# Second cross attention of a two-layer perceiver kernel: the last key's values as a four-row block diagonal

## The chip, the cores and the metric

The kernel runs on one core of one Trainium2 chip. The metric is the device time of one launch in microseconds; the number compared is the median over runs. TensorE, VectorE, ScalarE, GpSimd and SyncE appear in the profile as PE (matmuls) and PEld (weight loads), DVE, ACT, POOL and SP.

## The reference, cut to what matters

The program is two layers of cross attention, self attention and a feed-forward part on x of 32 batches x 32 tokens x 512 features. Each layer's cross attention reads a context of 257 keys per batch. The part in question is the cross attention of the second layer (16 heads of 32 features):

```python
q = (Q @ wq.T).reshape(b, s, HEADS, DIM_K).transpose(0, 2, 1, 3)
k = (K @ wk.T).reshape(b, n_k, HEADS, DIM_K).transpose(0, 2, 1, 3)
v = (V @ wv.T).reshape(b, n_k, HEADS, DIM_K).transpose(0, 2, 1, 3)
scores = jnp.einsum('bhsd,bhtd->bhst', q, k) * inv_sqrt_dk
scores = jnp.where(mask, scores, jnp.float32(-1000000000.0))
weights = jax.nn.softmax(scores, axis=-1)
out = jnp.einsum('bhst,bhtd->bhsd', weights, v)
out = out.transpose(0, 2, 1, 3).reshape(b, s, d)
return out @ wo_w.T + wo_b
```

With n_k = 257, a batch has two full blocks of 128 keys and one key more. That last key is the subject of the change.

## The kernel before, in words

All engines run programs written out by hand, joined by semaphores. A plan (`plan`, class `Jobs`) lists every result that TensorE leaves in PSUM in order, with its bank and the engine that drains it; `ready` counts TensorE's results, `act_drained` and `dve_drained` the drains. Dense products are done as three products of split operands (`split_product`, lines 775 to 777: high x high, high x low, low x high), and matmuls on plain f32 operands show as two instructions each in the trace; transposes show as one.

The second cross attention is a loop over 32 batches. In turn `b`, TensorE does, in this order:

- keys of batch b (`k4`, 48 products 128x256 wide), values of its first 128 keys (`v4 b 0`, 12 products 128x512);
- for batch v = b - 1: eight 128x128 transposes of the softmax weights in `S4` (`p4`, line 1120) and four transposes of the last key's weights (`l4`, line 1125), each of one column of 128 partitions into one row of 128;
- values of the second 128 keys of batch b (`v4 b 1`, 12 products), then the scores of batch b (`s4`, line 1135, 16 small products on 32x32 pieces of the array);
- for batch v: the attention output (`o4`). For each of four head blocks `hb`, eight products with 32-column weights over the two full key blocks (line 1151: two blocks x four heads `hl`, each head writing its own 32 partitions), then four products for the last key (line 1153: weights one row x 32 columns from `vrow`, moving one row x 32 from `pl4`).

VectorE applies mask, maximum, sum and normalisation to `S4` (lines 2088 to 2097), ScalarE does the exponentials (L1512), casts the context (L1482, from buffer `CT4` to `CTh`), copies the transposed weights to SBUF (L1504 to `PT4`, L1506 to `pl4`) and drains `o4` (L1508). The last keys of all 32 batches are projected once before the loop (`kl`, `vl`); the values lie in `VL`, one partition per batch. SyncE's queue loads per turn the context of batch b into one of two `CT4` buffers and one row of `VL` into `vrow` (an SBUF to SBUF copy of 2 KB, two buffers); in turns 2 to 24 it also stores a zero tile `Z` to a DRAM buffer of the last stage. In turn 1 it waits until `VL` is written and the transposes `t5` are done, since `vrow` lies over the buffer `XN` that they read.

The first cross attention (whose source lines near 880 to 910 aren't part of the change) already treats its last key in another form: line 894 transposes 128 partitions x 4 columns at once, and line 908 multiplies with weights of four rows x 128 columns, after products on 32-column weights (line 903).

Of the kernel before, what the change touches and what calls it, by code (L numbers as in the profile page):

```python
# [11 lines left out]
F32 = mybir.dt.float32  # L12
# [5 lines left out]
P = 128  # L18
D = 512
C = D // P  # L20
BATCH, SEQ = 32, 32
# [5 lines left out]
KEYS = 257  # L27
KT = 2
HEADS, DK = 16, 32
HG = 4  # L30
# [4 lines left out]
NC4 = 2  # L35
NVR = 2
# [281 lines left out]
    return J  # L318


def build(nc, x, ctx, ctx_t, ctx_last, mask, units, vecs, rows, scalars, small, small2, jbd, con, dis, xs_dram, ys_dram, out):
    J = plan()

    with ExitStack() as stack:
# [3 lines left out]
        def sem(name):  # L328
            return stack.enter_context(nc.semaphore(name))
# [74 lines left out]
        ident = cst[:, 0:P]  # L404
# [23 lines left out]
        ready = sem("ready")  # L428
        act_drained = sem("act_drained")
# [2 lines left out]
        w_full = [sem(f"w_full{i}") for i in range(NW6)]  # L432
        zero_made = sem("zero_made")
        zeroed = sem("zeroed")
        dis_in = sem("dis_in")
        sel_ready = sem("sel_ready")
        idx_ready = sem("idx_ready")
# [26 lines left out]
        vrow_in = [sem(f"vrow_in{i}") for i in range(NVR)]  # L464
# [54 lines left out]
        def banks(key, n=1):  # L519
            b = J.bank[key]  # L520
            return PS[:, b, :] if n == 1 else PS[:, b:b + n, :]
# [35 lines left out]
        KTb, Vb, CT4, S4, PT4 = take[0:2], take[2:4], take[4:6], take[6:8], take[8:10]  # L557
# [4 lines left out]
        VL = sc[:, 512:1024]  # L562
        pl4 = sc[:, 1024:2048].rearrange("p (n d) -> p n d", n=2)
        vrow = XN
        Z = pool_area[:, 4 * 4096 - D:]
# [47 lines left out]
        def _(sp):  # L613
# [68 lines left out]
            for i in range(CT_EARLY, BATCH + CT_EARLY + 3):  # L682
# [4 lines left out]
                b = i - CT_EARLY - 2  # L687
# [15 lines left out]
            for b in range(BATCH):  # L703
                if b >= NC4:
                    sp.wait_ge(ct_split, b - NC4 + 2)
                sp.dma_start(CT4[b % NC4], ctx_t[b, :, :, 0:KT * P]).then_inc(ctx4_in[b % NC4], 16)
                if b == 1:
                    sp.wait_ge(act_drained, J.drain["vl",][1])
                    sp.wait_ge(ready, J.ready["t5", T - 1])
                if b >= 1:  # L710
                    v = b - 1
                    if v >= NVR:
                        sp.wait_ge(ready, J.ready["o4", v - NVR])
                    sp.dma_start(vrow[0:1, v % NVR, :], VL[v:v + 1, :]).then_inc(vrow_in[v % NVR], 16)
                if b == NC4:
                    sp.wait_ge(zero_made, 1)
                if NC4 <= b < NC4 + NT:
                    sp.dma_start(xs_dram[b - NC4], Z).then_inc(zeroed, 16)
            v = BATCH - 1
            sp.wait_ge(ready, J.ready["o4", v - NVR])  # L720
            sp.dma_start(vrow[0:1, v % NVR, :], VL[v:v + 1, :]).then_inc(vrow_in[v % NVR], 16)
            for u in range(28, TILE0):
                load_unit(u)
                if u == 29:
# [38 lines left out]
        def _(pe):  # L763
# [110 lines left out]
            for t in range(T + 1):  # L874
                if t < T:
                    wait(("qk", t // TG, C - 1))
                    wait_banks(("s", t))
                    for j in range(PB):
                        b = t * PB + j
                        pe.wait_ge(ctx_t_in[b % NCT], 16 * (b // NCT + 1))  # L880
                        for c in range(C):
                            mm = nc.tensor.matmul(banks(("s", t))[j * SEQ:(j + 1) * SEQ, 0:KEYS],  # L882
                                                  QK[:, c, b * SEQ:(b + 1) * SEQ], CT[b % NCT][:, c, 0:KEYS],
                                                  start=(c == 0), stop=(c == C - 1))
                        mm.then_inc(s_batch if j < PB - 1 else ready, 1)
                if t >= 1:
                    v = t - 1
                    pe.wait_ge(prob_ready, prob["s", v])
                    wait_banks(("pt", v))
                    bk = banks(("pt", v))  # L890
# [6 lines left out]
                    bk = banks(("u", v))  # L897
# [203 lines left out]
            for b in range(BATCH + 1):  # L1101
                if b < BATCH:
                    pe.wait_ge(ct_split, b + 2)
                    ct = CTh[:, b % NC4, :, :], CTl[:, b % NC4, :, :]
                    wait_banks(("k4", b))
                    bk = keys_of(b)
                    for m in range(C):
                        for c in range(C):
                            mm = split_product(bk[:, m, :], cut(wk, slice(None), c, slice(m * P, (m + 1) * P)),
                                               cut(ct, slice(None), c, slice(None)), c == 0, c == C - 1)  # L1110
                    mm.then_inc(ready, 1)
                    context_values(b, ct, 0)
                if b >= 1:
                    v = b - 1
                    pe.wait_ge(prob_ready, prob["s4", v])
                    wait_banks(("p4", v))
                    bk = banks(("p4", v), 2)
                    for k in range(KT):
                        for hl in range(HG):
                            mm = nc.tensor.transpose(bk[:, k, hl * P:(hl + 1) * P], S4[v % 2][:, hl, k * P:(k + 1) * P], ident)  # L1120
                    mm.then_inc(ready, 1)
                    wait_banks(("l4", v))
                    bk = banks(("l4", v))
                    for hl in range(HG):
                        mm = nc.tensor.transpose(bk[0:1, hl * P:(hl + 1) * P], S4[v % 2][:, hl, KT * P:KEYS], ident)
                    mm.then_inc(ready, 1)
                if b < BATCH:
                    context_values(b, ct, 1)
                    wait(("k4", b))
                    wait_banks(("s4", b))  # L1130
                    bk = banks(("s4", b), 4)
                    for hb in range(C):
                        for hl in range(HG):
                            hs = slice(hl * DK, (hl + 1) * DK)
                            mm = nc.tensor.matmul(bk[hb * SEQ:(hb + 1) * SEQ, hl, 0:KEYS], A0[hs, hb, b * SEQ:(b + 1) * SEQ],  # L1135
                                                  KTb[b % 2][hs, hb, :], start=True, stop=True)
                    mm.then_inc(ready, 1)
                if b >= 1:
                    wait(("l4", v))
                    wait(("v4", v, 1))  # L1140
                    pe.wait_ge(vrow_in[v % NVR], 16 * (v // NVR + 1))
                    wait_banks(("o4", v))
                    bk = banks(("o4", v))
                    for hb in range(C):
                        for k in range(KT + 1):
                            for hl in range(HG):
                                out_ = bk[hl * DK:(hl + 1) * DK, hb * SEQ:(hb + 1) * SEQ]
                                hs = slice((hb * HG + hl) * DK, (hb * HG + hl + 1) * DK)
                                ps = slice((hl * C + hb) * SEQ, (hl * C + hb + 1) * SEQ)
                                if k < KT:  # L1150
                                    nc.tensor.matmul(out_, Vb[v % 2][:, k, hs], PT4[v % 2][:, k, ps], start=(k == 0), stop=False)  # L1151
                                else:
                                    mm = nc.tensor.matmul(out_, vrow[0:1, v % NVR, hs], pl4[0:1, v % 2, ps], start=False, stop=True)  # L1153
                    mm.then_inc(ready, 1)


# [116 lines left out]
        def _(act):  # L1273
# [105 lines left out]
            for t in range(T + 1):  # L1379
# [4 lines left out]
                if t >= 1:  # L1384
                    v = t - 1
# [104 lines left out]
            for b in range(BATCH + 1):  # L1490
                if b + 1 < BATCH:
                    high_context(b + 1)
                if b < BATCH:
                    act.wait_ge(ready, J.ready["k4", b])
                    step(nc.scalar.copy(KTb[b % 2][:, :, KT * P], KL[:, :, b]))
                    nc.scalar.copy(KTb[b % 2][:, :, 0:KT * P], keys_of(b)).then_inc(act_drained, 1)
                if b == BATCH - 1:
                    next_after("3.k")
                if b == BATCH:
                    next_after("3.v")  # L1500
                if b >= 1:
                    v = b - 1
                    act.wait_ge(ready, J.ready["p4", v])
                    nc.scalar.copy(PT4[v % 2], banks(("p4", v), 2)).then_inc(act_drained, 1)  # L1504
                    act.wait_ge(ready, J.ready["l4", v])
                    nc.scalar.copy(pl4[0:1, v % 2, :], banks(("l4", v))[0:1, :]).then_inc(act_drained, 1)  # L1506
                    act.wait_ge(ready, J.ready["o4", v])
                    nc.scalar.copy(T1h[:, :, v * SEQ:(v + 1) * SEQ], banks(("o4", v))[:, 0:P].rearrange("p (h q) -> p h q", h=C)).then_inc(high, 1)  # L1508
                if b < BATCH:
                    act.wait_ge(bias_ready, soft["s4", b])  # L1510
                    for hb in range(C):
                        ins = nc.scalar.activation(S4[b % 2][:, hb, :], S4[b % 2][:, hb, :], ACT.Exp, bias=tiny[:, 7 + b % 2, hb:hb + 1],  # L1512
                                                   accum_out=tiny[:, 9 + b % 2, hb:hb + 1])
                        if hb == C - 1:
                            ins.then_inc(exp_ready, 1)
                        else:
                            step(ins)
# [762 lines left out]
```

## Time and profile before

| | |
|---|---|
| median of 3 runs | 1834.05 us (1823.58 to 1836.29) |
| the profiled execution's own time | 1833.97 us |
| its span, first to last instruction | 1832.2 us |
| PE busy | 1648.9 us, 90% |
| PEld busy | 1324.9 us, 72% |
| DVE busy | 941.8 us, 51% |
| ACT busy | 646.2 us, 35% |
| POOL busy | 139.8 us, 8% |
| mean granted TensorE clock | 0.953 |

A busy share says how long an engine had something in flight, not that it set the time. Matmuls are pipelined: one's listed duration overlaps those of its neighbours, so what one costs is read from the distance between starts. The granted clock is given as a share of 2.4 GHz.

### The profile page before, as it was taken

The page shows a single profiled execution, that of the slowest core. Times are in us where ns is not written, and L with a number is a line of the kernel's source. Part 1 is how long each engine was busy: PE and PEld are TensorE (multiplying, and loading weights), DVE is VectorE, ACT ScalarE, POOL GpSimd, SP SyncE. Part 2 cuts the span into 40 slices and gives each one's busy share as a digit, 9 for nine tenths or more (in the row PEclk, how much of TensorE's full clock was granted, in tenths as well). Part 3 has the DMA queues.
Part 4 walks back from the last instruction along what each step waited for, and adds up shares of the span by engine and source line. Part 5 has one row for each costly group of instructions (what it writes and reads, how often), then busy time and mean ns, then how long its engine had stood idle before and what let it go on. Part 6 is the DMA issues. An engine that isn't in the chain of part 4 may idle for free.

```text
span 1832.2 us, 37869 instructions
## 1 busy us (share of the span) xinstructions
PE 1648.9 (90%) x16852; PEld 1324.9 (72%) x16852; DVE 941.8 (51%) x1370; ACT 646.2 (35%) x1138; POOL 139.8 (8%) x144
## 2 busy tenths in 40 slices
PE   4988789999888999988999999999989888778887
PEld 3733677887666788877888888888777666666765
DVE  4331774336336465563555555555551465566765
ACT  2212053234434321123333333333325112366761
POOL 1200520001000000030000000000021000300003
PEclk9999899999889899999999999999989899999999
DMA  5198001111100111111111111111111000589884
GB/s 206 59 372 323 3 24 52 46 47 52 47 25 4 47 47 46 52 55 46 54 53 54 54 54 54 54 42 36 44 37 47 30 4 2 195 301 326 298 296 155
DMA packets 60129, 171.43 MB, mean 94 GB/s; under 512 B 6432, under 2 KB 23328, under 8 KB 49600
## 3 DMA queue, kind: packets, MB, share of 16 engines
q1 hardware_dynamic: 57408, 160.62, 25.3%
q0 software_dynamic: 2560, 8.39, 1.4%
q8 instruction: 134, 2.20, 0.5%
q14 instruction: 27, 0.22, 0.0%
HBM read 150.57 MB, written 18.35 MB: 92 GB/s over the span
## 4 chain that ended last, share of the span: by engine, by line
PE 72%; DVE 10%; issue 6%; ACT 5%; DMA 5%; POOL 2%; SPq 1%; POOLq 0%; DVEq 0%; ACTq 0%
PE PS L775 20%; PE PS L777 19%; PE PS L776 19%; DMA pool_area<-xs_dram 3%; PE PS L1151 2%; PE PS L1006 2%; PE PS L1120 2%; PE PS L882 1%; PE PS L903 1%; DVE Wl L1727 1%; PE PS L1153 1%; DVE bns L1662 1%; PE PS L1135 1%; ACT Wh L1290 1%; ACT SCP L1324 1%
## 5 line engine op out<-in xcount | busy, mean ns | idle before, releaser
L775 PE MATMUL PS<-T1h,Wh 128*128 128x512 f32 x512 | 208.6, 408 | 23.6 <-DVE T1l L1740 11.7
L776 PE MATMUL PS<-T1l,Wh 128*128 128x512 f32 x512 | 205.7, 402 | 0.0
L777 PE MATMUL PS<-T1h,Wl 128*128 128x512 f32 x512 | 205.6, 402 | 0.0
L1727 DVE TENSOR_TENSOR Wl<-W,Wh 128x2048 fp32r<-128x2048 f32 x58 | 132.8, 2291 | 109.8 <-ACT Wh L1290 109.8
L1290 ACT CAST Wh<-W 128x2048 fp32r<-128x2048 f32 x58 | 110.7, 1910 | 121.9 <-PE PS L777 110.9
L1600 POOL TENSOR_TENSOR rs<-ve,half 128x1 f32<-128x1 f32 (+1 forms) x64 | 46.8, 731 | 1386.3 <-DVE ve L1677 1060.3
L775 PE MATMUL PS<-CTh,Wh 128*128 128x256 f32 x512 | 148.0, 289 | 0.6 <-ACT SCP L1488 0.6
L776 PE MATMUL PS<-CTl,Wh 128*128 128x256 f32 x512 | 144.6, 282 | 0.0
L777 PE MATMUL PS<-CTh,Wl 128*128 128x256 f32 x512 | 144.5, 282 | 0.0
L775 PEld LDWEIGHTS PS<-T1h,Wh 128*128 128x128 f32 x512 | 100.5, 196 | 46.6 <-DVE T1l L1740 12.8
L2083 DVE COPY pool_area<-PS 128x512 f32<-128x512 f32 x64 | 44.3, 691 | 165.7 <-PE PS L777 165.7
L775 PE MATMUL PS<-Wh,B1h 128*128 128x512 f32 x320 | 126.6, 395 | 0.0
L777 PE MATMUL PS<-Wh,B1l 128*128 128x512 f32 x320 | 124.7, 390 | 0.0
L776 PE MATMUL PS<-Wl,B1h 128*128 128x512 f32 x320 | 124.6, 389 | 0.0
L777 PEld LDWEIGHTS PS<-T1h,Wl 128*128 128x128 f32 x512 | 100.0, 195 | 21.9
L776 PEld LDWEIGHTS PS<-T1l,Wh 128*128 128x128 f32 x512 | 100.6, 196 | 20.9
L775 PE MATMUL PS<-Wh,CTh 128*128 128x512 f32 x256 | 103.4, 404 | 0.0
L777 PE MATMUL PS<-Wh,CTl 128*128 128x512 f32 x256 | 100.2, 391 | 0.0
L776 PE MATMUL PS<-Wl,CTh 128*128 128x512 f32 x256 | 100.1, 391 | 0.0
L775 PEld LDWEIGHTS PS<-CTh,Wh 128*128 128x128 f32 x512 | 97.7, 191 | 2.3 <-issue 1.0
L776 PEld LDWEIGHTS PS<-CTl,Wh 128*128 128x128 f32 x512 | 97.9, 191 | 0.0
L777 PEld LDWEIGHTS PS<-CTh,Wl 128*128 128x128 f32 x512 | 97.9, 191 | 0.0
(319 smaller groups left out, 3365.2 us busy)
## 6 DMA issues: line engine op xcount, KB each, us to landing
W<-units_dram SPq DMA_DIRECT2D x58, 1024.0 KB, 5.1
pool_area<-units_dram SPq DMA_DIRECT2D x23, 1024.0 KB, 6.5
pool_area<-ctx_t_dram SPq DMA_DIRECT2D x32, 512.0 KB, 4.0
T1f<-ctx_dram SPq DMA_DIRECT2D x25, 512.0 KB, 6.6
H<-ctx_t_dram SPq DMA_DIRECT2D x15, 516.0 KB, 7.9
T1f<-ctx_t_dram SPq DMA_DIRECT2D x12, 516.0 KB, 7.8
xs_dram<-pool_area SPq DMA_DIRECT2D x23, 256.0 KB, 2.3
pool_area<-xs_dram SPq DMA_DIRECT2D x23, 256.0 KB, 5.5
```

Source lines behind the costliest of these rows:

```text
L775: nc.tensor.matmul(out_, a[0], b[0], start=first, stop=False)
L776: nc.tensor.matmul(out_, a[0], b[1], start=False, stop=False)
L777: return nc.tensor.matmul(out_, a[1], b[0], start=False, stop=last)
L882: mm = nc.tensor.matmul(banks(("s", t))[j * SEQ:(j + 1) * SEQ, 0:KEYS], QK[:, c, b * SEQ:(b + 1) * SEQ], CT[b % NCT][:, c, 0:KEYS], start= ...
L903: mm = nc.tensor.matmul(bk[j * SEQ:(j + 1) * SEQ, :], PT1[:, v % 2, k * P + j * SEQ:k * P + (j + 1) * SEQ], CK[b % NCK][:, k, :], start=(k ...
L1006: mm = nc.tensor.matmul(bk[js, hl, hb * SEQ:(hb + 1) * SEQ], a_, k[hs, hb, ts], start=(i == 0), stop=(i == len(pairs) - 1))
L1120: mm = nc.tensor.transpose(bk[:, k, hl * P:(hl + 1) * P], S4[v % 2][:, hl, k * P:(k + 1) * P], ident)
L1151: nc.tensor.matmul(out_, Vb[v % 2][:, k, hs], PT4[v % 2][:, k, ps], start=(k == 0), stop=False)
L1290: nc.scalar.copy(high_w(u), raw(u)).then_inc(w_high, 1)
L1600: nc.gpsimd.tensor_tensor(rs[:, t, 0:n], ve[:, t, 0:n], half[:, 0:n], ALU.pow).then_inc(power_ready, 1)
L1727: nc.vector.tensor_tensor(low_w(u), raw(u), high_w(u).bitcast(F32), ALU.subtract).then_inc(w_split, 1)
L2083: nc.vector.tensor_copy(Vb[b % 2][:, k, :], banks(("v4", b, k))).then_inc(dve_drained, 1)
```

## The change

The values of the last key are laid out in a new DRAM buffer `vd_dram` of 32 x 4 x 512, as a block diagonal: for each batch and each head block, row `hl` holds the 32 values of head `hl` in its own 32 columns and zeros elsewhere. SyncE fills it once, in turn 1: a store of the zero tile to the whole buffer (256 KB), a wait for it, four stores of strided 128-byte pieces from `VL`, and a wait for them. Per turn, `vrow` is then four rows of 2 KB read from that buffer. The four one-column transposes of `l4` become one of four columns, the copy to `pl4` is 4x128 in place of 1x512, and for each head block one product of 4x128 weights and 4x32 moving takes the place of four of 1x32 and 1x32: four of them per batch in place of sixteen.

```diff
@@ SyncE's queue, turn b == 1
                     sp.wait_ge(act_drained, J.drain["vl",][1])
                     sp.wait_ge(ready, J.ready["t5", T - 1])
+                    sp.wait_ge(zero_made, 1)
+                    sp.dma_start(vd_dram.rearrange("b l d -> (b l) d"), Z).then_inc(vd_zeroed, 16)
+                    sp.wait_ge(vd_zeroed, 16)
+                    for hl in range(HG):
+                        sp.dma_start(vd_dram[:, hl, :].rearrange("b (h l d) -> b h l d", l=HG, d=DK)[:, :, hl, :],
+                                     VL[0:BATCH, :].rearrange("b (h l d) -> b h l d", l=HG, d=DK)[:, :, hl, :]).then_inc(vd_in, 16)
+                    sp.wait_ge(vd_in, 16 * HG)
                 if b >= 1:
                     v = b - 1
                     if v >= NVR:
                         sp.wait_ge(ready, J.ready["o4", v - NVR])
-                    sp.dma_start(vrow[0:1, v % NVR, :], VL[v:v + 1, :]).then_inc(vrow_in[v % NVR], 16)
-                if b == NC4:
-                    sp.wait_ge(zero_made, 1)
+                    sp.dma_start(vrow[0:HG, v % NVR, :], vd_dram[v]).then_inc(vrow_in[v % NVR], 16)
@@ TensorE, l4
-                    for hl in range(HG):
-                        mm = nc.tensor.transpose(bk[0:1, hl * P:(hl + 1) * P], S4[v % 2][:, hl, KT * P:KEYS], ident)
-                    mm.then_inc(ready, 1)
+                    nc.tensor.transpose(bk[0:HG, 0:P], S4[v % 2][:, :, KT * P], ident).then_inc(ready, 1)
@@ TensorE, o4
                     for hb in range(C):
-                        for k in range(KT + 1):
+                        for k in range(KT):
                             for hl in range(HG):
...
-                                if k < KT:
-                                    nc.tensor.matmul(out_, Vb[v % 2][:, k, hs], PT4[v % 2][:, k, ps], start=(k == 0), stop=False)
-                                else:
-                                    mm = nc.tensor.matmul(out_, vrow[0:1, v % NVR, hs], pl4[0:1, v % 2, ps], start=False, stop=True)
+                                nc.tensor.matmul(out_, Vb[v % 2][:, k, hs], PT4[v % 2][:, k, ps], start=(k == 0), stop=False,
+                                                 skip_group_check=True)
+                        mm = nc.tensor.matmul(bk[:, hb * SEQ:(hb + 1) * SEQ], vrow[0:HG, v % NVR, hb * P:(hb + 1) * P],
+                                              pl4[0:HG, v % 2, hb * SEQ:(hb + 1) * SEQ], start=False, stop=True, skip_group_check=True)
@@ ScalarE
-                    nc.scalar.copy(pl4[0:1, v % 2, :], banks(("l4", v))[0:1, :]).then_inc(act_drained, 1)
+                    nc.scalar.copy(pl4[0:HG, v % 2, 0:P], banks(("l4", v))[0:HG, 0:P]).then_inc(act_drained, 1)
```

## Rows read from the trace of the kernel before

**Rows 1.** Windows, batch loop: busy of PE, PEld, DVE, ACT, POOL, clock, DMA share, GB/s.

```profile
880.00:1320.00 440.00, 440.00 (x6140) 377.51 (x6109) 229.82 (x289) 170.87 (x406) 0.00 (x0) 1.00 0.17 49
```

**Rows 2.** Chain that ended last, two turns: start, length, what.

```profile
997.76 0.87 PE PS L1120 x8
1013.02 0.87 PE PS L1120 x8
```

**Rows 3.** Timeline of one turn: the transposes of `p4` and `l4`.

```profile
1012.63 1.02 PEld L1120 LDWEIGHTS PS<-cst,pool_area 128*128 128x128 f32 x8
1013.62 0.41 PEld L1125 LDWEIGHTS PS<-cst,pool_area 128*1 128x1 f32 x4
1014.05 0.19 PEld L775 LDWEIGHTS PS<-Wh,CTh 128*128 128x128 f32 x1
```

**Rows 4.** Groups by shape, whole trace: busy us, mean ns of one.

```profile
L1125 PE MATMUL PS<-cst,pool_area 128*1 128x128 f32 x128 | 19.7, 277 | 0.0
L894 PE MATMUL PS<-cst,PL 128*4 128x128 f32 x8 | 2.2, 273 | 0.0
```

**Rows 5.** Timeline, weight loads of `o4`'s last head block.

```profile
1019.06 0.22 PEld L1151 LDWEIGHTS PS<-pool_area 128*32 128x32 f32 x16
1019.32 0.15 PEld L1153 LDWEIGHTS PS<-SCP,XN 1*32 1x32 f32 x8
1019.51 0.19 PEld L775 LDWEIGHTS PS<-CTh,Wh 128*128 128x128 f32 x1
```

**Rows 6.** Timeline of the first cross attention: four-row weights between 32-column ones.

```profile
104.62 0.29 PEld L908 LDWEIGHTS PS<-H,pool_area 4*128 4x128 f32 x2 [1.41 <-issue]
105.67 0.79 PEld L882 LDWEIGHTS PS<-H,pool_area 128*32 128x32 f32 x5 [0.76 <-issue]
```

**Rows 7.** Views of lines 1153 and 908: load ns min/median/max, first and last start.

```profile
L1153 PEld LDWEIGHTS PS<-SCP,XN x1024: 101/104/149, 865.4 to 1338.5; 1*32 1x32 f32 x171
L908 PEld LDWEIGHTS PS<-H,pool_area x8: 181/182/184, 104.6 to 170.9; 4*128 4x128 f32 x8
```

**Rows 8.** Timeline: f32 products, full-width weights, 56 or fewer moving columns.

```profile
1566.41 1.64 PEld L1225 LDWEIGHTS PS<-tiny,jb 128*128 128x128 f32 x14
1567.97 1.87 PEld L1228 LDWEIGHTS PS<-tiny,jb 128*128 128x128 f32 x16
```

**Rows 9.** Timeline: four transposes with weights of 32x128, before the loop.

```profile
838.70 0.32 PEld L1091 LDWEIGHTS PS<-cst,pool_area 32*128 32x128 f32 x4 [0.37 <-issue]
```

**Rows 10.** Timeline: the work of DVE and ACT around the products of one turn.

```profile
1009.00 1.23 DVE L2097 TENSOR_TENSOR pool_area<-pool_area,tiny 128x1028 f32<-128x1028 f32 x1
1014.84 0.57 ACT L1506 COPY SCP<-PS 1x512 f32<-1x512 f32 x1
1017.67 0.35 PE L1151 MATMUL PS<-pool_area 128*32 128x32 f32 x16
```

**Rows 11.** Timeline at the loop's start: SP's queue, ACT's third context cast, POOL's memset.

```profile
803.10 0.52 POOL L1625 MEMSET pool_area<- 128x512 f32 x1
...
839.41 0.62 SPq L714 DMA_DIRECT2D XN<-SCP  x1
840.08 0.59 SPq L706 DMA_DIRECT2D pool_area<-ctx_t_dram  x1
840.71 1.50 SPq L714 DMA_DIRECT2D XN<-SCP  x1
...
857.95 1.03 ACT L1482 CAST CTh<-pool_area 128x1024 fp32r<-128x1024 f32 x1
```

**Rows 12.** DMA issues: count, KB each, median us from issue to landing.

```profile
pool_area<-ctx_t_dram SPq DMA_DIRECT2D x32, 512.0 KB, 4.0
xs_dram<-pool_area SPq DMA_DIRECT2D x23, 256.0 KB, 2.3
ys_dram<-pool_area SPq DMA_DIRECT2D x23, 256.0 KB, 5.7
XN<-SCP SPq DMA_DIRECT2D x32, 2.0 KB, 1.9
```

More of the change, by code:

```diff
@@ L318, in plan, with build @@
     return J
-def build(nc, x, ctx, ctx_t, ctx_last, mask, units, vecs, rows, scalars, small, small2, jbd, con, dis, xs_dram, ys_dram, out):
+def build(nc, x, ctx, ctx_t, ctx_last, mask, units, vecs, rows, scalars, small, small2, jbd, con, dis, xs_dram, ys_dram, vd_dram, out):
     J = plan()
@@ L434, in build @@
         zeroed = sem("zeroed")
+        vd_zeroed = sem("vd_zeroed")
+        vd_in = sem("vd_in")
         dis_in = sem("dis_in")
@@ L720, in _ @@
             sp.wait_ge(ready, J.ready["o4", v - NVR])
-            sp.dma_start(vrow[0:1, v % NVR, :], VL[v:v + 1, :]).then_inc(vrow_in[v % NVR], 16)
+            sp.dma_start(vrow[0:HG, v % NVR, :], vd_dram[v]).then_inc(vrow_in[v % NVR], 16)
             for u in range(28, TILE0):
@@ L2275 @@
     args += [nc.dram_tensor(k, (NT, P, D), F32, kind="Internal").ap() for k in ("xs_dram", "ys_dram")]
+    args.append(nc.dram_tensor("vd_dram", (BATCH, HG, D), F32, kind="Internal").ap())
     args.append(nc.dram_tensor("out_dram", (T, P, D), F32, kind="ExternalOutput").ap())
```

## The prediction

> **What bounds the kernel now.** I read the windows first, to see who is busy where the change acts. In the steady part of the batch loop TensorE is busy for 440 of 440 us at a granted clock of 1.00 (the 2.4 GHz level), VectorE for 230, ScalarE for 171 [rows 1]. The chain that ended last repeats TensorE's transposes every 15.26 us [rows 2], which is one turn. So what TensorE gains or loses in a turn counts whole, 32 times over, as long as nothing else comes late. Then the timeline of one turn, for the two places that change: `l4` [rows 3] and `o4` [rows 5]. A group's listed duration says little about its cost, because loads and matmuls overlap; what a group costs is the distance from its first weight load to that of the next group.
>
> **Transposes.** The four of `l4` take 1014.05 - 1013.62 = 0.43 us, 0.108 each [rows 3]. One with four columns in place of one is in this trace too (L894), with 273 ns against 277 [rows 4]: the columns of weights don't matter here, so it costs what one costs, 0.11. Saved: 3 x 0.108 = 0.32 us a turn. I see no other end: they are queued back to back and TensorE waits for nothing there.
>
> **Products.** A head block of `o4` has 16 instructions on 32-column weights (L1151, 1019.06 to 1019.32, 0.26 us) and then 8 for the last key (L1153, 1019.32 to 1019.51, 0.19 us) [rows 5]. The first stay. The second are cheap because the four heads lie side by side on the array: all eight loads last 0.15 us together and one lasts 0.104 [rows 7], so the last begins 0.046 us after the first. What remains, 0.19 - 0.046 = 0.144 us, is the last load, its matmul and the wait until the other kind of weights may follow.
>
> The new product is two instructions (f32) with weights of 4 x 128. The trace has that very load: L908, whose two loads last 0.29 us together and 0.182 each [rows 6, 7]. The second begins 0.108 us after the first, and each is 0.182 - 0.104 = 0.078 us longer than one of 32 columns. Four rows in place of 128 buy nothing. That it is the load and not the matmul that sets the pace for few moving columns is seen at L1225: 14 instructions in 1567.97 - 1566.41 = 1.56 us, 0.111 each [rows 8]. So a head block's last key costs 0.108 + 0.144 + 0.078 = 0.33 us in place of 0.19: 0.14 more, 0.56 a turn.
>
> Ends for this term, since no row shows a 4 x 128 product of 32 columns between 32-column ones. Low: at the pace of four transposes on 32 x 128 weights, 0.32 / 4 = 0.08 us each [rows 9], the second load begins at 0.08 and the remainder is the plain 0.144: 0.224, that is 0.034 more, 0.14 a turn. High: the full-width product has to let all four heads' sums land first, and the heads after it have to let it land, a second remainder of 0.144: 0.47, 0.28 more, 1.14 a turn. I take 0.33, because L908 is the same shape of weights, entered from 32-column weights and left to them: its loads were not early (TensorE's loader idle 1.41 us before them) and the next load came after its matmuls [rows 6].
>
> **Who hides what.** Around the products, nothing else becomes late. The softmax of a batch ends at 1009.00 + 1.23 = 1010.23, its transposes begin at 1012.63, 2.4 us later [rows 3, 10]; a longer `o4` lies between scores and transposes and moves both alike at worst. The copies for `o4` end at 1014.84 + 0.57 = 1015.41, the products begin at 1017.67, 2.26 us later [rows 10]; the new copy of 128 columns in place of 512 is shorter still, and what it saves lies in that slack. Only in the last turn, with no other batch's work between, does TensorE wait for that copy: less than 0.57 us gained, once, against four dearer head blocks, so I count nothing.
>
> **SyncE's queue.** In turn 1 the fill, four strided stores and two waits go ahead of the first `vrow` row and of everything behind it: the context of batch 2, the next row, the zero stores. Before, the context of batch 2 was issued at 840.08, and ScalarE casts it at 857.95 [rows 11]. Now, from 839.41: the fill lands after 2.3 us like other stores of the same zero tile, four stores are issued in 4 x 0.6, they land 1.9 to 5.7 us later (the copies of 2 KB, and stores under load), the row is issued in 0.6 [rows 11, 12]. That is 7.2 to 11 us; the context then lands 4.0 us later, between 850.6 and 854.4, and has 3.5 us or more left before 857.95. The worst from these rows: the fill 5.7, each issue 1.50, the landing 5.7: 18.9 us, and the context at 862.3, 4.4 us late, once. I take nothing. The row for batch 0 is needed later than that cast, since the cast is ahead of the copies for `o4` on ScalarE. The wait for the zero tile costs nothing even a turn earlier: its memset ended at 803.62 [rows 11]. Later rows of `vrow` come from DRAM, 8 KB instead of 2, issued two turns (30.5 us) before use; even the 4.0 us of a context load is hidden [rows 2, 12].
>
> **Sum.** Per turn + 0.56 - 0.32 = + 0.24 us; by 32 turns + 7.7 us. The profiled execution took 1833.97 us, of which 1832.2 are its span, and lies 0.1 from the median of 1834.05. 1834 + 8 = 1842 us. By the ends of the product's cost: 32 x (0.14 - 0.32) = - 6, that is 1828, and 32 x (1.14 - 0.32) = + 26, that is 1860.
>
> **Rivals.**
> *Faster, by the count of instructions.* If an instruction has a price of its own whatever its width, 0.19 / 8 = 0.024 us by L1153, two in place of eight save 0.143 a head block, 0.57 a turn, with the transposes 0.89: 32 x 0.89 = 28 us, 1805 us. For it: the products of one row and 32 columns are tiny, so their pace must come from something other than the sums. Against it: the 16 of L1151 come at 0.26 / 16 = 0.016 each, below that price, and full-width loads at 0.111 [rows 5, 8]. It decides if the new pair takes 0.05 us from its first load to the next group. The Trainium skill, page "TensorE: Matmul & The Clock Gate", section "Wait — 56ns, not 53.3ns?", gives such a floor of about 25 ns between starts however few the columns; L1153 looks like it, L1151 falls below it.
> *Faster, by loads that go ahead.* If the first wide load runs while the last 32-column matmuls drain, 0.108 goes from each head block: 0.22, about what the low end has, 1828 us. Against it: the loader's idle time before L908. The same page, section "The mechanism", says that the weight loads may be pulled ahead of matmuls in flight when they go to other rows of the array; here the rows overlap, and L908 agrees that they aren't.
> *Slower, by a second drain.* The high end above: a full-width product joins sums that four heads write separately, so it could wait for the last of them and hold up the next eight. It decides from 0.28 us more a head block: 1860 us. For it: each change of weight width already shows a remainder of 0.144. Against it: L1153 joins the same sums and shows only one.
> *The context of batch 2 late*: at most 4.4 us once, inside the range.
>
> **How the numbers follow.** Forecast 1842 (alone 1836 to 1849): 0.62. Loads ahead or cheaper, 1828: 0.16. Count of instructions, 1805: 0.06. Second drain, 1860: 0.10. The rest, 0.06, is the spread of runs, 1823.58 to 1836.29 before. A measurement of this kernel can tell about 1% from no change, that is 1815.7 to 1852.4. Faster by more: 0.06 + 0.01; slower by more: 0.10 + 0.04; within: 0.79. A range of 1824 to 1852 leaves out the count of instructions, the second drain and a little of the spread, no more than 0.2.
>
> **What would show it.** In the changed kernel one transpose row in a turn with 0.11 us to the next load; eight instructions with 4 x 128 weights a batch, pairs 0.108 apart, each pair 0.33 us from first load to the next group; a turn of 15.50 us in the chain; TensorE still busy throughout; ScalarE's third context cast still near 858. Wrong if the pair takes under 0.27 us (then the transposes win) or above 0.45, if the turn changes by more than the two places explain, or if TensorE shows idle time near 866.

## The result and the profile after

The changed kernel took 1852.81 us (median of 4 runs, 1848.17 to 1862.92) against 1835.17 before (4 runs, 1823.58 to 1842.43): a ratio of 1.0085, with an interval of 1.0051 to 1.0119, 16 us slower. (The ratio is an estimate over the runs and not the quotient of the two medians, which is 1.0096; the text goes by the ratios.) Measured again with ten runs (r1 below) the ratio was 1.0074, 1.0048 to 1.0101, 13.6 us. The forecast was 8 us slower.

The page after: TensorE has 864 instructions fewer (15988 for 16852) and is busy 23.5 us longer.

```profile
span 1851.8 us, 36146 instructions
PE 1672.4 (90%) x15988; PEld 1349.3 (73%) x15988; DVE 942.4 (51%) x1370; ACT 635.7 (34%) x1138; POOL 140.1 (8%) x144
```

The same window of the batch loop, with the columns of [rows 1]: TensorE still never waits.

```profile
880.00:1320.00 440.00, 440.00 (x5230) 380.13 (x5235) 224.05 (x282) 156.74 (x394) 0.00 (x0) 1.00 0.15 47
```

The chain that ended last (start, length, what), which answers to [rows 2]. A turn is now 958.17 - 942.67 = 15.50 us for 15.26. But the last two rows are 32.48 us apart, two turns and 1.48 us.

```profile
942.67 0.87 PE PS L1127 x8
958.17 0.87 PE PS L1127 x8
...
1159.58 0.87 PE PS L1127 x8
1192.06 0.87 PE PS L1127 x8
```

The timeline of the weight loads in one turn, for [rows 3] and [rows 5] (L1131 is the merged transpose, L1155 the full key blocks, L1157 the last key, L782 the next dense product). The transpose takes 943.38 - 943.27 = 0.11 us for 0.43. A wide pair takes 947.62 - 947.29 = 0.33 us for 0.19, its two loads last 0.29 together as L908's did [rows 6], and the narrow products beside it take 947.89 - 947.62 = 0.27, as before.

```profile
943.27 0.09 PEld L1131 LDWEIGHTS PS<-cst,pool_area 128*4 128x4 f32 x1
943.38 0.19 PEld L782 LDWEIGHTS PS<-Wh,CTh 128*128 128x128 f32 x1
...
947.01 0.24 PEld L1155 LDWEIGHTS PS<-pool_area 128*32 128x32 f32 x16 [0.41 <-issue]
947.29 0.29 PEld L1157 LDWEIGHTS PS<-SCP,XN 4*128 4x128 f32 x2
947.62 0.22 PEld L1155 LDWEIGHTS PS<-pool_area 128*32 128x32 f32 x16
947.89 0.29 PEld L1157 LDWEIGHTS PS<-SCP,XN 4*128 4x128 f32 x2
...
949.41 0.19 PEld L782 LDWEIGHTS PS<-CTh,Wh 128*128 128x128 f32 x1
```

SyncE's queue at the loop's start and ScalarE's third context cast, for [rows 11]. L713 fills the buffer, L716 are the four strided stores, L723 the row, L708 the context of batch 2.

```profile
844.13 0.34 SPq L713 DMA_DIRECT2D vd_dram<-pool_area  x1
846.53 1.79 SPq L716 DMA_DIRECT2D vd_dram<-SCP  x4
849.44 0.26 SPq L723 DMA_DIRECT2D XN<-vd_dram  x1
849.74 0.55 SPq L708 DMA_DIRECT2D pool_area<-ctx_t_dram  x1
...
862.67 1.03 ACT L1487 CAST CTh<-pool_area 128x1024 fp32r<-128x1024 f32 x1
```

The context is issued 849.74 - 844.13 = 5.6 us after the fill and 12.9 us before its cast: the chain is hidden, and TensorE is busy without a break from 853 to 880 us. That everything here stands 4.7 us later than in [rows 11] (the cast at 862.67 for 857.95) isn't the fill's: its issue, the first thing that is new, already begins at 844.13 where the first `vrow` copy began at 839.41, with a mean granted clock up to there of 0.94 for 0.95.

So the turn grew by exactly the 0.24 us of the sum. What the sum didn't have are single turns of 17.0 us. They are the subject of most of the experiments.

### The profile page after: what moved, and what is told of

Read it like the earlier page. It is cut to its first block, busy times and chain, and to the rows that moved or that the text cites. A ratio compares the mean times of both kernels' runs of the same rounds, so it can differ in the third digit from the quotient of the medians.

```text
span 1851.8 us, 36146 instructions
## 1 busy us (share of the span) xinstructions
PE 1672.4 (90%) x15988; PEld 1349.3 (73%) x15988; DVE 942.4 (51%) x1370; ACT 635.7 (34%) x1138; POOL 140.1 (8%) x144
## 4 chain that ended last, share of the span: by engine, by line
PE 73%; DVE 9%; DMA 6%; issue 5%; ACT 4%; POOL 2%; SPq 1%; POOLq 0%; DVEq 0%; ACTq 0%
PE PS L782 20%; PE PS L783 19%; PE PS L784 19%; DMA pool_area<-xs_dram 4%; PE PS L1157 2%; PE PS L1155 2%; PE PS L1013 2%; PE PS L1127 2%; PE PS L910 1%; DVE Wl L1732 1%; DVE bns L1667 1%; PE PS L1140 1%; PE PS L889 1%; PE PS L1027 1%; DMA T1f<-ctx_dram 1%
## 5 line engine op out<-in xcount | busy, mean ns | idle before, releaser
L782 PE MATMUL PS<-T1h,Wh 128*128 128x512 f32 x512 | 208.9, 408 | 21.4 <-DVE T1l L1745 11.7
L782 PE MATMUL PS<-CTh,Wh 128*128 128x256 f32 x512 | 148.9, 291 | 0.6 <-ACT SCP L1493 0.6
L782 PEld LDWEIGHTS PS<-T1h,Wh 128*128 128x128 f32 x512 | 100.6, 197 | 44.4 <-DVE T1l L1745 12.8
L782 PE MATMUL PS<-Wh,B1h 128*128 128x512 f32 x320 | 126.7, 396 | 0.0
L782 PE MATMUL PS<-Wh,CTh 128*128 128x512 f32 x256 | 103.7, 405 | 0.0
L782 PEld LDWEIGHTS PS<-CTh,Wh 128*128 128x128 f32 x512 | 98.7, 193 | 2.3 <-issue 1.0
```

The costliest lines, as they stand in the source:

```text
L782: nc.tensor.matmul(out_, a[0], b[0], start=first, stop=False)
```

## The experiments

Three theories stood. A: the array's time in a turn is all of it, 7.7 us, and the rest is the spread of executions. B: the new buffer, its fill or the reads from DRAM cost something outside the turns. C: the change lets TensorE's clock fall at times inside the loop.

The turns are read from ScalarE's copy of the transposed weights, which runs once a turn; "loop" is from its first to its 32nd start. Each row of this table is one trace and one ratio to the kernel before. A turn counts as lengthened when it is at least 0.6 us above the run's usual turn; the last of the 31 distances, which has no next batch's keys and values in it, is left out of that count.

| run | turn, us | lengthened turns | loop, us | ratio (interval) |
|---|---|---|---|---|
| before | 15.25 | 0 | 473.2 | |
| changed, first trace | 15.50 | 1 | 481.6 | 1.0085 (1.0051 to 1.0119) |
| r1 changed again | 15.50 | 8 | 492.4 | 1.0074 (1.0048 to 1.0101) |
| r2 before, with the fill | 15.26 | 0 | 473.3 | 1.0012 (0.9986 to 1.0039) |
| r3 changed, buffer elsewhere | 15.50 | 4 | 486.3 | 1.0091 (1.0061 to 1.0122) |
| r4 narrow | 14.94 | 0 | 463.4 | 0.9953 (0.9926 to 0.9981) |
| r5 two passes, wide | 14.82 | 0 | 459.8 | 0.9962 (0.9944 to 0.9979) |
| r6 two passes, narrow | 14.20 | 0 | 441.2 | 0.9843 (0.9812 to 0.9873) |
| r7 narrow, lengthened | 15.86 | 9, the clock falls in 4 | 506.3 | 1.0190 (1.0158 to 1.0221) |
| r8 changed, stretch split | 15.68 | 0 | 483.1 | 1.0103 (1.0070 to 1.0137) |
| r9 two passes, narrow, flags | 14.20 | 0 | 441.4 | 0.9843 (0.9806 to 0.9880) |
| r10 four transposes | 15.83 | 0 | 490.4 | one run, 1857.68 us |
| r11 each wide product twice | 16.40 | 19 | 542.9 | one run, 1909.68 us |
| r12 products of 64 columns | 15.10 | 0 | 468.1 | one run, 1832.78 us |

### r1 to r4: is it the array, the buffer or the clock

**r1.** The changed kernel, unedited. 

> The changed kernel again. Its first trace has turns of 15.50 us for 15.26 (32 x 0.24 = 7.7 us), while the ratio 1.0085 is 15.6 us. Theory A (the array alone: pairs of wide loads at 0.33 us for 0.19, less three transposes; the rest is spread between executions): ratio about 1.004, 8 us. Theory B (the new DRAM buffer, its fill or the rows read from DRAM cost as much again outside the turns): ratio again about 1.0085, and the surplus in the same stretches as in the first trace (before and behind the loop). Theory C (the wide products lower the granted clock at times): ratio in between or above, with dips of the granted clock inside the loop, which the kernel before does not have.

The surplus stayed and eight of the 30 turns were long. The chain shows two neighbours of 17.0 us:

```profile
971.55 0.87 PE PS L1127 x8
988.56 0.87 PE PS L1127 x8
1005.60 0.87 PE PS L1127 x8
```

The windows of half a microsecond inside the second of them (columns as in [rows 1]: length, then busy and count of PE, PEld, DVE, ACT and POOL, granted clock, DMA) show why:

```profile
991.50:992.00 0.50, 0.50 (x4) 0.35 (x2) 0.00 (x0) 0.00 (x0) 0.00 (x0) 1.00 0.00 0
992.50:993.00 0.50, 0.50 (x42) 0.10 (x13) 0.50 (x1) 0.00 (x0) 0.00 (x0) 1.00 0.00 0
...
995.00:995.50 0.50, 0.50 (x8) 0.46 (x4) 0.50 (x1) 0.10 (x1) 0.00 (x0) 1.00 0.00 0
995.50:996.00 0.50, 0.50 (x4) 0.50 (x4) 0.47 (x2) 0.17 (x1) 0.00 (x0) 0.51 0.13 33
...
998.00:998.50 0.50, 0.50 (x4) 0.50 (x3) 0.00 (x0) 0.50 (x3) 0.00 (x0) 0.50 0.58 152
998.50:999.00 0.50, 0.50 (x4) 0.50 (x4) 0.00 (x0) 0.50 (x3) 0.00 (x0) 0.58 0.84 164
999.00:999.50 0.50, 0.50 (x6) 0.50 (x6) 0.21 (x2) 0.50 (x3) 0.00 (x0) 1.00 1.03 348
```

TensorE is busy in every window and waits for nobody, and yet the granted clock falls from 1.00 to 0.50 (2.4 to 1.2 GHz) at 995.5, just when the small products, which run from 992.25 to 995.29 in this turn, have given way to dense ones. It comes back at about 998.9, and 1.5 us of the 3.4 are lost. That is theory C's sign; the kernel before has no such turn in the loop.

**r2.** The kernel before plus the buffer and its fill: the seven lines of the diff under `b == 1`, nothing else but that the later wait for the zero tile falls away. 

> The kernel before, with the new DRAM buffer, its fill in turn 1 and the waits, but the products and transposes of before, which don't read it. Theory A: the fill is hidden, turn 15.26 us, ratio 1.000. Theory B: most of the surplus stays, ratio 1.004 or above. Theory C: ratio 1.000 and no dip in the loop.

Turn 15.26, ratio 1.0012 with 1 inside the interval. The fill is hidden, and B is gone as far as it means the fill or the new buffer's being there.

**r3.**

```diff
-    args.append(nc.dram_tensor("vd_dram", (BATCH, HG, D), F32, kind="Internal").ap())
+    vd_dram = ys_dram[0].rearrange("(b l) d -> b l d", l=HG)
```

> The changed kernel with the block diagonal in the first tile of a DRAM buffer that is there anyway and is written only in the last stage, so that no address of another buffer moves. Theory A: as the changed kernel, about 1.004, turn 15.50. Theory B, if by addresses: 1.004 where the changed kernel has 1.0085. Theory C: as the changed kernel, above 1.004, with dips.

1.0091, like the changed kernel, four long turns: no matter of addresses.

**r4.** The merged transpose and the four-row `vrow` stay; the product goes back to 32 columns, with four rows.

```diff
-                        mm = nc.tensor.matmul(bk[:, hb * SEQ:(hb + 1) * SEQ], vrow[0:HG, v % NVR, hb * P:(hb + 1) * P], ...
+                        for hl in range(HG):
+                            hs = slice((hb * HG + hl) * DK, (hb * HG + hl + 1) * DK)
+                            mm = nc.tensor.matmul(bk[hl * DK:(hl + 1) * DK, hb * SEQ:(hb + 1) * SEQ], vrow[0:HG, v % NVR, hs], ...
```

> The changed kernel, but each head block's last key again as four products of 32-column weights, now with four rows each (4 x 32 weights of the block diagonal, 4 x 32 moving): the merged transpose without the wide loads. Theory A (wide loads are the cost, rows are free): a head block's last key back at 0.19 us, turn 15.26 - 0.32 = 14.94, 10 us faster than before, ratio 0.994. Rival (rows cost something, or the transposes were hidden): turn 15.26 or above, ratio 1.000. Theory B: 8 us above that, ratio about 0.999. Theory C: ratio 0.994 and no dip of the clock in the loop.

Turn 14.94 to the hundredth, no long turn, 0.9953: the merged transpose alone is a gain of 9 us, and four rows cost what one did. It also settles the reads of `vrow` from DRAM, which this run has too. From r4 to the changed kernel the turns explain 32 x 0.56 = 18 us; the medians of that job, 1826.67 and 1853.87, differ by 27, the ratios by 0.0121, which is 22. The long turns account for what lies between.

### r5 to r8: what the change of width costs, and what lets the clock fall

**r5.** One line more: the four wide products in a loop over `hb` of their own, behind all the others. The output of this run and of r6 leaves out sums over the full key blocks. It is the start flag that does it, since r9 differs from r6 in that alone and has all the sums; I take it, without a run that shows it, that the flag of a later head block ends the pending sums of the earlier ones in its bank. Instructions and shapes are those of the full computation. 

> The changed kernel with the attention output in two passes over the four head blocks: first all products on 32-column weights, then the four wide ones, so two changes of weight width a turn in place of eight. Theory A with its remainder (0.145 to 0.155 us at each change of width): the 64 narrow instructions take 64 x 0.0074 + 0.155 = 0.63 us for 4 x 0.27, the eight wide loads 7 x 0.108 + 0.222 = 0.98 for 4 x 0.33; 0.79 less a turn, 14.71 us, and with it a stretch of small products of about 2.3 us instead of 3.04. Rival (the pace of loads alone, no price at the change): turn stays at 15.50. On the clock: turns of 17.0 us, each 1.5 us longer than the rest with the clock at half for 3.4 us, were seen 1, 8 and 4 times in the three traces with wide products and never in those without. If they come from the length of the stretch of small products (3.04 us with wide products, 2.48 before), none here; if from wide products as such, they stay.

```profile
945.91 0.67 PEld L1155 LDWEIGHTS PS<-pool_area 128*32 128x32 f32 x64 [0.41 <-issue]
946.62 0.96 PEld L1158 LDWEIGHTS PS<-SCP,XN 4*128 4x128 f32 x8
947.62 0.19 PEld L782 LDWEIGHTS PS<-CTh,Wh 128*128 128x128 f32 x1
```

In this timeline of a turn the 64 narrow instructions take 946.62 - 945.91 = 0.71 us (0.63 expected, 4 x 0.27 before), the eight wide ones 1.00 (0.98 expected, 4 x 0.33 before). The turn is 14.82, 0.68 less than the changed kernel's, where 0.79 was expected: a price lies at each change of width, and the rival, loads alone, falls. The small products now run 1.7 us after 0.65 of scores, and no turn is long.

**r6.** Two passes as in r5, with r4's narrow products. 

> The merged transpose, 32-column weights for the last key (4 x 32, as in the narrow run), and two passes: all products over the full key blocks, then the sixteen of the last key. Theory A: 0.63 us for the first pass, 31 x 0.0066 + 0.144 = 0.35 for the second, 0.97 in place of 4 x 0.455 = 1.82; turn 14.94 - 0.85 = 14.09 us, ratio to the kernel before about 0.980, no long turns. Rival (pace of loads alone): turn 14.94, ratio 0.995.

Turn 14.20 (14.09 expected), ratio 0.9843.

**r7.** r4 with all products of two of the four head blocks made a second time, into columns P and up of the bank, which nobody reads. 

> The narrow run with extra work that is not part of the computation: for two of the four head blocks all products a second time into unused columns of the bank. No wide loads, but the stretch of small products is lengthened by 2 x 0.455 us to about 3.4 us. Turn 14.94 + 0.91 = 15.85 us. If the length of the stretch of small products is what lets the clock fall, there are turns 1.5 us longer than the others; if wide loads, all turns are 15.85.

The base turn is 15.86 as expected, and nine turns are longer, all in one part of the loop. ScalarE's copies (timeline) stand 18.04 and 16.67 us apart there, and the windows show the granted clock of that part at 0.95.

```profile
974.19 1.02 ACT L1523 COPY pool_area<-PS 128x1024 f32<-128x1024 f32 x1 [2.51 <-PE PS L1127]
992.23 1.02 ACT L1523 COPY pool_area<-PS 128x1024 f32<-128x1024 f32 x1 [2.51 <-PE PS L1127]
1008.90 1.02 ACT L1523 COPY pool_area<-PS 128x1024 f32<-128x1024 f32 x1 [2.51 <-PE PS L1127]
...
981.54 0.37 PE L784 MATMUL PS<-CTh,Wl 128*128 128x256 f32 x1 [0.66 <-issue]
...
999.11 0.18 PE L1171 MATMUL PS<-SCP,XN 4*32 4x32 f32 x1 [0.63 <-issue]
...
981.00:981.50 0.50, 0.00 (x0) 0.00 (x0) 0.50 (x1) 0.00 (x0) 0.00 (x0) 0.78 0.05 16
992.00:1009.00 17.00, 16.37 (x261) 13.89 (x260) 8.02 (x11) 5.66 (x15) 0.00 (x0) 1.00 0.17 49
957.00:1101.00 144.00, 139.00 (x2151) 118.61 (x2149) 65.72 (x83) 45.53 (x114) 0.00 (x0) 0.95 0.16 46
```

But unlike in r1, TensorE also waits here: it is busy for 139 of 144 us. Each of the nine long turns has one wait of 0.5 to 1.05 us for which the profile shows no cause ("issue"), and no other turn has one. The clock falls in only four of the nine (the turn of 18.04 us is one, that of 16.67 has 1.00 throughout), each time during such a wait or 0.5 us behind it. In the other 21 turns the same narrow stretch of 3.4 us runs without a wait, and the clock stays at 1.00. So wide loads aren't needed for a fall, but that a longer stretch of small products is enough without them isn't shown: all four falls have a wait beside them.

**r8.** The changed kernel, `v4 b 1` in two halves, the second between `s4` and `o4` (the plan's and VectorE's order follow):

```diff
-                    context_values(b, ct, 1)
+                    context_values(b, ct, 1, range(0, C // 2))
                     wait(("k4", b))
...
                     mm.then_inc(ready, 1)
+                    context_values(b, ct, 1, range(C // 2, C))
```

> The changed kernel with six of the twelve dense products of the second key block's values moved between the scores and the attention output, so that the small products lie in two stretches (0.65 and about 2.4 us) with 1.4 us of dense products between them. Turn 15.50 us plus one or two changes of width, 15.6 to 15.9. If the length of the stretch lets the clock fall, no long turns; if the wide loads, long turns as before.

The scores and the attention output are now apart (loads of L1142 and L1158; the wide pair is unchanged at 0.33), and no turn is long. The last row is the time after the 32nd copy.

```profile
945.46 0.23 PEld L1142 LDWEIGHTS PS<-pool_area 32*32 32x32 f32 x32 [0.36 <-ACT SCP L1514]
947.70 0.22 PEld L1158 LDWEIGHTS PS<-pool_area 128*32 128x32 f32 x16 [0.37 <-issue]
947.96 0.29 PEld L1160 LDWEIGHTS PS<-SCP,XN 4*128 4x128 f32 x2
...
870.00:1330.00 460.00, 460.00 (x5449) 390.50 (x5449) 231.72 (x297) 163.63 (x415) 0.00 (x0) 1.00 0.16 48
1348.80:1861.80 513.00, 431.57 (x4793) 344.55 (x4792) 278.35 (x345) 205.66 (x242) 53.76 (x56) 0.88 0.42 150
```

This agrees with the length of the stretch, but it is one trace, and the changed kernel's own products had none in r10's trace either. Nor is it a gain: the extra change of width costs 0.18 us a turn, and the ratio of 1.0103 is more than the loop's 10 us explain. In this trace the time after the 32nd copy is 513 us against 498 before, and the granted clock there is 0.88 for 0.92:

```profile
1334.60:1832.20 497.60, 418.98 (x4820) 333.24 (x4818) 278.30 (x345) 206.45 (x242) 53.68 (x56) 0.92 0.44 154
```

That is about 0.04 x 513 / 0.5 = 41 us more at half clock, by 1.5 us lost in 3.4 an estimated 18 us, so the clock accounts for about all of the 15. Why it is lower there stays open.

### r9 to r12: a faster version, and each term by itself

**r9.** r6 with the flag on the first head block only.

```diff
-                                ..., PT4[v % 2][:, k, ps], start=(k == 0), stop=False,
+                                ..., PT4[v % 2][:, k, ps], start=(hb == 0 and k == 0), stop=False,
```

> The two passes with 32-column weights again (turn 14.20 us in the run before), with the start flag only on the first head block's first product in each head's partitions, so that the first pass of one head block leaves the sums of the others pending and the last key is added to all. Same instructions, so turn 14.20 us, no long turns, ratio about 0.984.

1807.65 us, 0.9843 of the kernel before: faster than both kernels. Its weight loads in a turn:

```profile
951.98 0.67 PEld L1155 LDWEIGHTS PS<-pool_area 128*32 128x32 f32 x64 [0.41 <-issue]
952.69 0.34 PEld L1160 LDWEIGHTS PS<-SCP,XN 4*32 4x32 f32 x32
953.07 0.19 PEld L782 LDWEIGHTS PS<-CTh,Wh 128*128 128x128 f32 x1
```

The whole of `o4` takes 953.07 - 951.98 = 1.09 us, where the kernel before took 1.84 and the changed one 2.40.

**r10.** The merged transpose four times, into four column ranges of the bank. 

> The changed kernel with the merged transpose made four times, three of them into columns of the bank that nothing reads. My term: 3 x 0.108 = 0.32 us, turn 15.50 + 0.32 = 15.82 us (turns lengthened by a fall of the clock apart). Rival (transposes hidden beside other work): 15.50.

Turn 15.83: the term for the transposes is right.

```profile
940.40 0.41 PEld L1132 LDWEIGHTS PS<-cst,pool_area 128*4 128x4 f32 x4
...
956.23 0.41 PEld L1132 LDWEIGHTS PS<-cst,pool_area 128*4 128x4 f32 x4
```

**r11.** Each wide product a first time into columns P and up, which nobody reads. 

> The changed kernel with each wide product made twice, the first time into columns that nothing reads: two more loads of 4 x 128 a head block, no further change of weight width. My term says two more loads at 0.108: turn 15.50 + 8 x 0.108 = 16.36 us. Rival (the cost is at the change of width and loads beside it are cheap): turn under 16.0. The stretch of small products grows to about 3.9 us, so more turns should be lengthened by the clock than with the change alone.

Base turn 16.40 (16.36 expected): a further pair costs 879.16 - 878.94 = 0.22 us where no width changes, and the last pair still 0.34 up to the narrow products. Nineteen of 30 turns are long, by 1.5 us or twice that, and the granted clock over the loop is 0.92.

```profile
878.94 0.29 PEld L1157 LDWEIGHTS PS<-SCP,XN 4*128 4x128 f32 x2
879.16 0.30 PEld L1159 LDWEIGHTS PS<-SCP,XN 4*128 4x128 f32 x2
879.50 0.22 PEld L1155 LDWEIGHTS PS<-pool_area 128*32 128x32 f32 x16
...
880.00:1380.00 500.00, 500.00 (x5475) 440.55 (x5475) 227.55 (x287) 157.84 (x401) 0.00 (x0) 0.92 0.14 43
```

**r12.** Each wide product as two of 64 columns. 

> The changed kernel with each wide product cut into two of 64 columns (4 x 64 weights, four instructions a head block). If the time of a load goes by its columns and loads of different columns of the array run beside each other, the last of four loads starts about 0.06 us after the first and the head block's last key takes about 0.23 us in place of 0.33: turn about 15.1 us. If the number of wide instructions sets the price (0.108 each): 0.55 us, turn 16.4.

Turn 15.10, and 944.35 - 944.12 = 0.23 us for four instructions: twice the instructions, two thirds of the time.

```profile
944.12 0.19 PEld L1159 LDWEIGHTS PS<-SCP,XN 4*64 4x64 f32 x4
944.35 0.22 PEld L1155 LDWEIGHTS PS<-pool_area 128*32 128x32 f32 x16
```

## Why the prediction was right, and where its size was off

**Direction and mechanism: right.** A product of full width in place of four side by side lost more than the merged transpose gained.

**Transposes: right.** 0.11 for 0.43 in the trace after, 0.33 a turn in r10 for a predicted 0.32.

**Products: right.** 0.33 us a pair for a predicted 0.33. Its two parts hold singly as well: the load's pace (r11: 0.22 for two further loads) and the remainder at a change of width (r5: 0.68 us less a turn with six changes fewer, somewhat under the 0.79 that the remainder gave). Both ends of the range for this term are excluded, and so are the second drain (0.33, not 0.47), the loads that go ahead (0.22) and the count of instructions (r12). The low end rested on a misreading of [rows 9]: 0.32 us runs from the first load's start to the last one's end, and a load there lasts 0.14, so that the four begin (0.32 - 0.14) / 3 = 0.06 apart and not 0.08.

```profile
L1091 PEld LDWEIGHTS PS<-cst,pool_area x4: 133/138/140, 838.7 to 838.9; 32*128 32x128 f32 x4
```

The low end would then have been 0.20; the pair's 0.33 excludes that too. For the count of instructions the Trainium skill, "TensorE: Matmul & The Clock Gate", section "Wait — 56ns, not 53.3ns?", has a floor of about 25 ns between starts; in r9 the whole first pass takes 952.69 - 951.98 = 0.71 us for 64 instructions, 11 ns each, so side by side on the array it doesn't hold here.

**Sum for a turn: right**, 15.50 measured and forecast. In r4, r7, r10, r11 and r12 the same terms gave the turn to within 0.04 us. For the two-pass forms they came out 0.11 too short (14.71 for 14.82, 14.09 for 14.20), most of it in the first pass, 0.71 for 0.63.

**SyncE's queue: right**, a little pessimistic: 5.6 us to the context's issue for 7.2 to 11. **The last turn: right to leave out.** From the last transposes' copy to the products it takes 1348.93 - 1347.72 = 1.21 us for 1336.14 - 1334.61 = 1.53, 0.32 gained once by the smaller copy. The last distance between copies is also 15.30 for 15.62, but that is the transposes' again: r10, with the small copy and four transposes, has 15.62.

**The step that failed** is in the first paragraph: the granted clock of 1.00, read in the trace before, was carried over to the changed kernel as if it were a property of the stretch. The runs show that it depends on the instructions there. The missing term is 1.5 us for each turn in which the clock falls: 1, 8 and 4 turns in the three traces with the changed products in their place, none in r10's. Over those first three, the loop is 8.4, 19.1 and 13.1 us longer than before, 13.5 in the mean; the ratios of the same three say 15.6, 13.6 and 16.7, each to about 5 or 6. The turns' 31 x 0.24 = 7.4 are a little over half of the 13.5, the falls of the clock, 4.3 x 1.5 = 6.5, the rest. That the result still came out near the forecast is luck: nothing in the prediction bounds this term.

The clocks listed for every execution, traced or not, agree in size: 0.9435 in the mean of r1's ten and 0.9444 of r3's nine, for 0.9478 of the thirty before in that job and 0.9473 of r2 and of r4. From 0.9478 to 0.9435 is 0.0043 x 1850 / 0.5 = 16 us more at half clock, 4.7 falls of 3.4. They don't say where in the execution.

The traces' other differences, before and after the loop, come and go from run to run (r2's trace differs from that of the kernel before by 6.6 us in span at a ratio of 1.0012). They go with the granted clock of those parts: after the 32nd copy 498 us at 0.92 before, 504 at 0.90 in the first trace of the changed kernel, 505 at 0.89 in r1, 513 at 0.88 in r8.

What lets the clock fall is shown in part. In the three traces with the changed products all 13 falls begin 0.15 to 0.35 us after the end of the stretch of small products, with TensorE busy throughout. The stretch lasts 2.5 us before and 2.6 in r12 and is shorter in r5, r6 and r9: no long turn in any of these traces, nor in r2 and r4. It lasts 3.0 us after the change (none to eight long turns a trace) and 3.9 in r11 (nineteen, where the falls begin up to 0.8 us before the stretch ends or 0.65 after it). With the wide products in it, then, a longer stretch goes with more falls; and since r5 and r8 have as many wide products in shorter stretches and no fall, the wide products as such aren't the cause, as far as one trace each can say. Whether the length alone is enough is open: r7's 3.4 us without wide products gave falls only beside a wait. A run with the same narrow stretch and no wait would have to tell. Why a given turn is hit, and others with the same instructions aren't, stays open too.

## What to carry to other kernels

Count columns of weights and changes of width, not products: four products side by side on the array cost less than one across it, so merge what shares columns (the transpose) and leave what lies side by side alone; then group products of one width together, which was worth 0.74 us a turn here (r4 to r6) where the merge was worth 0.32. A granted clock read in a trace holds for that instruction stream only: when an edit lengthens a stretch of small products, count the turns one by one in the trace after, since a few at half clock can cost as much as the edit itself.

## What the runs showed of the hardware that I had not expected

The clock fell to 0.50 for 3.4 us with TensorE busy in every half microsecond before, in r1 at 995.5, and in 12 other turns of three traces in the same place. The Trainium skill, "TensorE: Matmul & The Clock Gate", section "HAM oscillation — how this bites in real kernels", has the abstract rule that gaps in which TensorE idles are to be avoided; the trace has no such gap there, so that rule alone would not have warned.

Side by side, 32-column f32 weights of 128 rows were loaded every 9 ns (r9: 0.67 us less one load's 0.11, for 64), and 64-column ones in 0.23 us for four with all that follows (r12); a full-width one of a product takes 0.11 with 4 rows (r11) as with 128 ([rows 8]).
